# Last feed-forward block: normalisation split between ScalarE and VectorE changed, last tile in four quarters

## The diff under test

In the last block ScalarE normalises both halves of tiles 0 to 6, as two operations of 1,024 columns; VectorE no longer normalises these tiles. VectorE takes the shift of a tile after the statistics of the next tile's first half. The last tile's product is computed in four quarters of 512 columns, each with its own PSUM bank, signal, add and statistics, and its normalisation is split at column 1280: VectorE has columns 0 to 1279, ScalarE the rest. The stores follow the same pieces. The helper of the statistics is split into three, and the first normalisation calls them in its old order.

```diff
--- before.py
+++ after.py
@@ -133,6 +133,9 @@
     def p_tile(t, k, n):
         o = (2 * (t % 2) + k) * B
         return P[t // 2][:, o:o + n * B]
+
+    F2_LAST = 2 * (NT * NS - 1)
+    LCUT = 1280
 
     def kvh(u):
         return (u // 2) % G
@@ -304,7 +307,7 @@
                             mm = T.matmul(bank(2 * (c % 2) + hq), w0s[c][:, dc, :], x1T[:, dc, hq * B:(hq + 1) * B],
                                           start=dc == 0, stop=dc == DC - 1)
                     mm.then_inc(f1_mm, 1)
-            for t in range(NT):
+            for t in range(NT - 1 if ns == NS - 1 else NT):
                 for dh in range(2):
                     i = 2 * (NT * ns + t) + dh
                     if i >= 2:
@@ -320,6 +323,12 @@
                             mm = T.matmul(bank(4 + 2 * dh + nb), dg[c][:, t * 128:(t + 1) * 128], w1s[c][:, o:o + B],
                                           start=c == 0, stop=c == NCK - 1)
                     mm.then_inc(f2_mm, 1)
+        for qn in range(4):
+            e.wait_ge(f2_add, F2_LAST - 1 + qn // 2)
+            for c in range(NCK):
+                mm = T.matmul(bank(4 + qn), dg[c][:, Q - 128:Q], w1s[c][:, qn * B:(qn + 1) * B],
+                              start=c == 0, stop=c == NCK - 1)
+            mm.then_inc(f2_mm, 1)
 
     def act(e):
         SC = nc.scalar
@@ -391,11 +400,13 @@
                 SC.activation(dg[c].ap(), PT[c % 2].ap(), AF.Gelu,
                               bias=b0fm[:, ns * NCK + c:ns * NCK + c + 1]).then_inc(gelu, 1)
         for t in range(NT):
-            ln_rstd(NT + t)
-            e.wait_ge(ln_nm, NT + t + 1)
-            e.wait_ge(a_rstd, NT + t + 1)
-            SC.activation(r[t][:, 1024:2048], r[t][:, 1024:2048], AF.Identity, bias=nmr[:, NT + t:NT + t + 1],
-                          scale=rstd[:, NT + t:NT + t + 1]).then_inc(o_act, 1)
+            k = NT + t
+            ln_rstd(k)
+            e.wait_ge(ln_nm, k + 1)
+            e.wait_ge(a_rstd, k + 1)
+            for lo, hi in ((0, 1024), (1024, D)) if t < NT - 1 else ((LCUT, D),):
+                SC.activation(r[t][:, lo:hi], r[t][:, lo:hi], AF.Identity, bias=nmr[:, k:k + 1],
+                              scale=rstd[:, k:k + 1]).then_inc(o_act, 1)
 
     def den_ln(e, u):
         e.wait_ge(den_mm, u + 1)
@@ -484,16 +495,18 @@
         fold(NU - 1)
         normalise(NU - 1)
 
-        def stats(k, t, col):
-            for i in (col // B, col // B + 1):
-                DV.bn_stats(stt[:, t, 6 * i:6 * i + 6], r[t][:, i * B:(i + 1) * B]).then_inc(ln_st, 1)
-            if col:
-                e.wait_ge(ln_st, 2 * (NT + t + 1) if k < NT else 4 * (k + 1))
-                DV.bn_aggr(mv[:, k, :], stt[:, t, :]).then_inc(ln_mv, 1)
-                e.wait_ge(a_rstd, k + 1)
-                e.wait_ge(ln_mv, k + 1)
-                DV.scalar_tensor_tensor(nmr[:, k:k + 1], mv[:, k, 0:1], -1.0, rstd[:, k:k + 1],
-                                        ALU.mult, ALU.mult).then_inc(ln_nm, 1)
+        def stats(t, i):
+            DV.bn_stats(stt[:, t, 6 * i:6 * i + 6], r[t][:, i * B:(i + 1) * B]).then_inc(ln_st, 1)
+
+        def aggr(k):
+            e.wait_ge(ln_st, 2 * (NT + k + 1) if k < NT else 4 * (k + 1))
+            DV.bn_aggr(mv[:, k, :], stt[:, k % NT, :]).then_inc(ln_mv, 1)
+
+        def shift(k):
+            e.wait_ge(a_rstd, k + 1)
+            e.wait_ge(ln_mv, k + 1)
+            DV.scalar_tensor_tensor(nmr[:, k:k + 1], mv[:, k, 0:1], -1.0, rstd[:, k:k + 1],
+                                    ALU.mult, ALU.mult).then_inc(ln_nm, 1)
 
         for j in range(2 * NT):
             p, t = divmod(j, NT)
@@ -503,14 +516,18 @@
                 e.wait_ge(d_r[t], 16)
             DV.tensor_add(half, PT[j % 2].ap(), half).then_inc(r_add, 1)
             e.wait_ge(r_add, j + 1)
-            stats(t, t, p * 1024)
+            stats(t, 2 * p)
+            stats(t, 2 * p + 1)
             if p:
+                aggr(t)
+                shift(t)
                 if t >= 2:
                     e.wait_ge(x_tr, 2 * (t - 1))
                 DV.tensor_scalar(xbf[t % 2].ap(), r[t].ap(), mv[:, t, 0:1], rstd[:, t:t + 1],
                                  ALU.subtract, ALU.mult).then_inc(x_bf, 1)
         for ns in range(NS):
-            for t in range(NT):
+            last = ns == NS - 1
+            for t in range(NT - 1 if last else NT):
                 if ns == 0:
                     e.wait_ge(b1a, t + 1)
                 for dh in range(2):
@@ -520,12 +537,28 @@
                     if ns:
                         e.wait_ge(f2_add, i - 2 * NT + 1)
                     DV.tensor_add(half, half, PT[2 + dh].ap()).then_inc(f2_add, 1)
-                    if ns == NS - 1:
+                    if last:
                         e.wait_ge(f2_add, i + 1)
-                        stats(NT + t, t, dh * 1024)
-                if ns == NS - 1:
-                    DV.tensor_scalar(r[t][:, 0:1024], r[t][:, 0:1024], mv[:, NT + t, 0:1], rstd[:, NT + t:NT + t + 1],
-                                     ALU.subtract, ALU.mult).then_inc(o_dve, 1)
+                        stats(t, 2 * dh)
+                        stats(t, 2 * dh + 1)
+                        if t and dh == 0:
+                            shift(NT + t - 1)
+                if last:
+                    aggr(NT + t)
+        t, k = NT - 1, 2 * NT - 1
+        for qn in range(4):
+            quarter = r[t][:, qn * B:(qn + 1) * B]
+            e.wait_ge(f2_mm, F2_LAST + qn + 1)
+            e.wait_ge(f2_add, F2_LAST - 2 * NT + 2)
+            DV.tensor_add(quarter, quarter, bank(4 + qn)).then_inc(f2_add, 1)
+            e.wait_ge(f2_add, F2_LAST + qn + 1)
+            stats(t, qn)
+            if qn == 0:
+                shift(k - 1)
+        aggr(k)
+        shift(k)
+        DV.tensor_scalar(r[t][:, 0:LCUT], r[t][:, 0:LCUT], mv[:, k, 0:1], rstd[:, k:k + 1],
+                         ALU.subtract, ALU.mult).then_inc(o_dve, 1)
 
     def pool(e):
         GP = nc.gpsimd
@@ -595,10 +628,15 @@
         e.wait_ge(wo_mm, 2 * NT)
         SY.dma_start(out=b1b.ap(), in_=b1f.partition_broadcast(128)).then_inc(d_b1, 16)
         for t in range(NT):
-            e.wait_ge(o_dve, t + 1)
-            SY.dma_start(out=out[t * 128:(t + 1) * 128, 0:1024], in_=r[t][:, 0:1024]).then_inc(d_out, 16)
-            e.wait_ge(o_act, t + 1)
-            SY.dma_start(out=out[t * 128:(t + 1) * 128, 1024:2048], in_=r[t][:, 1024:2048]).then_inc(d_out, 16)
+            row = out[t * 128:(t + 1) * 128, :]
+            for k in range(2):
+                if t < NT - 1:
+                    e.wait_ge(o_act, 2 * t + k + 1)
+                    lo, hi = k * 1024, (k + 1) * 1024
+                else:
+                    e.wait_ge(*((o_dve, 1) if k == 0 else (o_act, 2 * NT - 1)))
+                    lo, hi = ((0, LCUT), (LCUT, D))[k]
+                SY.dma_start(out=row[:, lo:hi], in_=r[t][:, lo:hi]).then_inc(d_out, 16)
         e.wait_ge(d_out, 16 * 2 * NT)
 
     with nc.Block() as block:
```

## The computation

```python
# x: (4, 2048, 2048); 16 query heads, 4 key/value heads of 128; hidden size 8192
x = layernorm(x + attention(x, W_q, W_k, W_v, W_o))       # over the last axis
D = gelu(x.astype(float16) @ W0.T + bias0)                # 8192 wide
E = D.astype(float16) @ W1.T + bias1                      # 2048 wide
x = layernorm(x + E)
# layernorm(v) = (v - mean(v)) / sqrt(var(v) + 1e-5)
```

## Baseline

| quantity | value |
|---|---|
| time, median of 3 runs | 1510.16 us (1508.25 to 1535.27) |
| profiled execution, its own time | 1509.09 us |
| its span, slowest core (core 2) | 1507.6 us (cores 1503.5 to 1507.6) |
| PE busy | 1460.8 us, 97% |
| DVE busy | 585.9 us, 39% |
| ACT busy | 439.1 us, 29% |
| chain that ended last, by engine | PE 90%, DVE 3%, DMA 2%, issue 2% |
| store of half a tile, issue to landing | 3.0 us (median of 16) |

### Profiler output for the unedited kernel

The page is one execution under the profiler, slowest core; times in us unless marked ns, Lnnn a source line. Parts: engine busy times, 40 slices in busy tenths (PEclk is TensorE's granted clock), DMA queues, the critical chain, the costliest instruction groups (busy, mean ns, idle before and its releaser), DMA issues.

```text
span 1507.6 us, 18011 instructions; the slowest of 8 cores (1503.5 to 1507.6 us)
## 1 busy us (share of the span) xinstructions
PE 1460.8 (97%) x6712; PEld 664.4 (44%) x6848; DVE 585.9 (39%) x626; ACT 439.1 (29%) x507; POOL 154.2 (10%) x219
## 2 busy tenths in 40 slices
PE   5799999999999999999999999999999999999997
PEld 2344444444444445444444444444444444444443
DVE  0234889888889445103013013013013023022057
ACT  0010888888889005410110110100100100100122
POOL 7000011000001100740100100100101001001000
PEclk9899999999999999999999999999999999999999
DMA  9960444111114940760750850940930921921513
GB/s 139 164 103 0 84 71 66 20 29 29 23 35 92 220 79 1 140 106 7 125 99 1 134 90 1 148 75 0 157 67 7 169 49 18 170 38 29 84 73 151
DMA packets 42389, 116.59 MB, mean 77 GB/s; under 512 B 4032, under 2 KB 16320, under 8 KB 41152
## 3 DMA queue, kind: packets, MB, share of 16 engines
q0 software_dynamic: 38128, 96.48, 40.3%
q1 hardware_dynamic: 4176, 18.94, 3.4%
HBM read 203.49 MB, written 8.39 MB: 141 GB/s over the span
## 4 chain that ended last, share of the span: by engine, by line
PE 90%; DVE 3%; DMA 2%; issue 2%; POOL 1%; ACT 1%; DVEq 0%; ACTq 0%; POOLq 0%
PE ps L320 26%; PE ps L304 26%; PE ps L191 8%; PE ps L256 7%; PE ps L206 7%; PE ps L230 6%; PE ps L291 4%; PE ps L148 3%; PE ps L152 3%; DMA wks<-wk 2%; DVE r L522 1%; DVE stt L489 1%; PE ps L215 1%; ACT P L345 1%; PE ps L267 0%
## 5 line engine op out<-in xcount | busy, mean ns | idle before, releaser
L320 PE MATMUL ps<-w1s,dg 128*128 128x512 bf16 x2007 | 442.0, 379 | 3.0 <-DVE r L522 0.5
L522 DVE TENSOR_TENSOR r<-r,ps 128x1024 f32<-128x1024 f32 x128 | 156.2, 1221 | 692.8 <-PE ps L320 681.6
L304 PE MATMUL ps<-x1T,w0s 128*128 128x512 bf16 x1757 | 386.1, 379 | 1.9
L320 PEld LDWEIGHTS ps<-w1s,dg 128*128 128x128 bf16 x2048 | 199.9, 98 | 244.0 <-issue 3.7
L345 ACT ACTIVATE P<-ps 128x1024 bf16<-128x1024 f32 x256 | 261.0, 1024 | 37.7 <-PE ps L206 32.3
L391 ACT ACTIVATE dg<-ps,b0fm 128x1024 bf16<-128x1024 f32 x56 | 62.3, 1113 | 711.6 <-PE ps L304 700.1
L304 PEld LDWEIGHTS ps<-x1T,w0s 128*128 128x128 bf16 x1792 | 175.3, 98 | 211.4
L206 PE MATMUL ps<-qr,kv 128*128 128x512 bf16 x510 | 151.7, 379 | 2.1 <-ACT P L345 1.8
L191 PE MATMUL ps<-xq,wqs 128*128 128x512 bf16 x512 | 149.8, 379 | 1.5
L230 PE MATMUL ps<-P,kv 128*128 128x512 bf16 x482 | 145.8, 379 | 0.8 <-ACT P L345 0.7
L206 PEld LDWEIGHTS ps<-qr,kv 128*128 128x128 bf16 x512 | 49.6, 98 | 64.1 <-issue 5.8
(11 more groups left out here) (60 smaller groups left out, 709.8 us busy)
## 6 DMA issues: line engine op xcount, KB each, us to landing
w0s<-w POOLq DMA_DIRECT2D x64, 512.0 KB, 14.3
w1s<-w POOLq DMA_DIRECT2D x64, 512.0 KB, 17.9
wqs<-wq POOLq DMA_DIRECT2D x16, 512.0 KB, 5.7
r<-xn SPq DMA_DIRECT2D x8, 1024.0 KB, 8.5
out<-r SPq DMA_DIRECT2D x16, 512.0 KB, 3.0
xo<-xT POOLq DMA_DIRECT2D x8, 512.0 KB, 57.7
woA<-wo POOLq DMA_DIRECT2D x16, 256.0 KB, 6.0
woB<-wo POOLq DMA_DIRECT2D x8, 512.0 KB, 18.7
```

Source lines behind the costliest of these rows:

```text
L304: mm = T.matmul(bank(2 * (c % 2) + hq), w0s[c][:, dc, :], x1T[:, dc, hq * B:(hq + 1) * B], start=dc == 0, stop=dc == DC - 1)
L320: mm = T.matmul(bank(4 + 2 * dh + nb), dg[c][:, t * 128:(t + 1) * 128], w1s[c][:, o:o + B], start=c == 0, stop=c == NCK - 1)
L522: DV.tensor_add(half, half, PT[2 + dh].ap()).then_inc(f2_add, 1)
```

## Forecast, written ahead of the run

TensorE was taken to bound nearly all of the span, VectorE the last 65 us. A last aggregate 3.4 us earlier plus 0.2 us from ScalarE's smaller final part took 3.6 from about 1509.2: 1505.7 us, range 1502.5 to 1509.5.

## On the chip

Run time went up by 1.5%.

| quantity | before | changed kernel |
|---|---|---|
| time, median of 7 runs | 1510.01 us (1507.96 to 1536.08) | 1532.01 us (1530.9 to 1736.43) |
| ratio, 95% interval | | 1.0148 (1.0135 to 1.016) |
| profiled execution, its own time | 1509.09 us | 1530.9 us |
| its span, slowest core | 1507.6 us | 1529.4 us |
| spans of the other cores | 1503.5 to 1507.0 us | 1528.2 us on core 3; 1501.4 to 1503.8 us on the other six |

What follows compares the result with a forecast made beforehand.

Steps and rivals of the forecast that it cites:

- its first sentence: Whole span: nearly all is TensorE's, its work stays as it is, and the change acts on the last 65 us alone.
- within 2%: Whole kernel: changed time within 2% of the time before, chance 0.98; faster or slower by over 2%, 0.01 each.
- 2.9 us behind TensorE at the last add: Last block before the change: sixteenth half could be added at 1495.5, was added at 1498.40 without a wait.
- 3.4 us earlier: Last block: last aggregate of the statistics at 1497.7 instead of 1501.10, a gain of 3.4 us.
- the quarter of the last tile: Last tile on VectorE: each quarter's add and statistics, with gaps, 1.5 us; four take 6.0 us, plus 0.1 for the shift.
- the tile before, whose second half: Last tile but one: second half added at 1488.6; its add, statistics and aggregate last until about 1491.6.
- VectorE ends the block: Last tile: TensorE's last quarter is ready by 1495.5, so VectorE still ends it, last aggregate at 1497.7.
- 0.2 us more: End of the span: ScalarE's smaller final part may give 0.2 us, the second store going out nearly behind the first.
- The total, 3.6 us: Whole kernel: some 3.6 us of about 1509.2 go, giving 1505.7 us, 0.2% faster.
- The strongest way to the other side: Last tile: slow quarters and a 640 KB store landing later use up the 3.6 us, giving 1510.5 us; no separate chance.

## Afterwards

### Why the prediction was right or wrong

The main cause of the measured 1532.01 us against 1510.01 us is not in the last block: a pair of cores computed with TensorE at a granted clock of 0.81 from about 54 to 210 us, in the projections and the beginning of attention, and came to the last block 27 us after core 0 of the same execution. On core 2, the slowest in both profiles, the whole difference adds up: it began the adds of the last block 25.6 us later than before (1469.29 against 1443.71), took 3.8 us less from there to the last aggregate of the statistics, and as long from there to the end (6.53 against 6.50), so its span grew by 21.8 us (1529.4 against 1507.6). What set off the low clock is open. It is not shown to be the change's doing. The same kernel, measured twice more, had the low clock in 1 of 11 and 0 of 11 executions and took 0.9978 (0.9968 to 0.9988) and 0.9976 (0.9966 to 0.9985) of the time of the kernel before, which itself had it in 8 of 27 and 2 of 14. Over all measurements it came to 8 of 29 executions of the changed kernel and 12 of 48 of the kernel before (two of the 12 judged by their times alone). The diff has nothing that runs before the last block, but for a helper of the first normalisation that is split in three and called in its old order.

The step of the prediction that failed is its first sentence, that the change leaves TensorE's work as it is and only the last 65 us need a sum. That is right of the work; as a forecast of the time it took one clock for granted in the first 1,440 us, and put the time of this part at no change; the runs showed it 26 us longer on the two cores with the low clock. The range, 1502.5 to 1509.5 us, left no room for an execution like that of 1535.27 us, which stood among the three times of the kernel before, 25 to 27 us above the others: about the size of such a stretch at 0.81, though no clock is on record for that execution. That the change stayed within 2%, to which the prediction gave 0.98, is no merit of its sum: the 1.5% measured come from the clock.

Point by point, the rest:

- VectorE was said to be 2.9 us behind TensorE at the last add, and to catch up once it no longer normalises and waits for ScalarE. Right: with only ScalarE's part of the change (it normalises tiles 0 to 6 whole, and the last tile keeps its two halves) the stretch from first add to last aggregate fell from 57.38 to 54.51 us, 2.87 us, and every add waits for TensorE again.
- The last aggregate was forecast 3.4 us earlier; counted from the first add it came 3.80 us earlier (53.58 against 57.38 us, the same to 0.02 us on all eight cores and in three profiled executions). The term that was too large is the quarter of the last tile, its add and statistics on VectorE: 1.5 us each was taken, and the four with the shift took 5.80 us (1489.73 to 1495.53) instead of 6.1; add and statistics of 512 columns cost 0.67 and 0.69 us and follow each other closely. The other 0.1 us is the tile before, whose second half took 2.89 us (1486.84 to 1489.73) instead of 3.0.
- With only the last tile cut in four quarters, and the normalisation left as before, the block is 0.5 us longer (57.89 us), while on top of ScalarE's part the quarters make it 0.93 us shorter (53.58 against 54.51). The launches fit that without proving it: 1506.5 us with ScalarE's part, 1505.98 and 1505.53 us with both, with ratios whose intervals overlap. As long as VectorE is late, cutting its work finer only makes the work longer (the last tile's adds and statistics take 5.7 us in quarters, 5.2 us in halves); once it waits for TensorE, a finer cut lets three quarters of the last tile be added before TensorE's end. The quarters still run without idle time up to the aggregate, so VectorE ends the block, as forecast.
- 0.2 us more were hoped for from ScalarE's smaller last part. They did not come: from last aggregate to the end of a core's span it took 6.18 to 6.50 us before and, when the changed kernel was measured again, 6.46 to 6.61 us, the third time 6.48 to 7.63 us. Its last store, of 384 KB, landed at least 3.6 us after its issue, where the stores before took 3.0 us.
- The total, 3.6 us, was nearly right where no core had the low clock: medians of 1505.95 (10 executions) and 1505.53 us (11) against 1509.16 (19) and 1508.99 us (12), 3.2 and 3.5 us less, near the 1505.7 us that were predicted. That it fits so well is in part luck, as two misses nearly cancel: the block gave 0.4 us more than forecast, and the end, from which 0.2 us were hoped for, gave nothing.

The strongest way to the other side that the prediction named, slow quarters and a late store of 640 KB, was not what happened (the quarters were faster than taken, and that store landed in 2.9 to 3.1 us when the kernel was measured again); a clock that differs between cores was no rival in it at all.

### What to carry to other kernels

Before a difference is explained by the change, look at span and granted clock of every core: if the clock differs in a part that the change doesn't touch, measure again, several times and among executions of the kernel before, and take the time of the changed stretch itself from the trace, where here it was the same to 0.02 us on every core. One outlying time among those of the kernel before is a warning that such a stretch may exist, and a range that leaves it out may be too narrow; here these stretches cost from about 20 to 300 us. And of two helpful edits the one that removes the lag comes first: in the traces of the last block, cutting the last tile finer lost 0.5 us while VectorE was late, and won 0.9 us when it no longer was.

### What the runs showed of the hardware

TensorE's clock had a level between 1.2 and 2.4 GHz. From 54 to 210 us core 2 was granted 0.81 in every part of 5 to 20 us, and its matmuls were evenly longer, not a mixture of two lengths. The matmuls of L155 that read the tiles `xo`, cores 0 and 2 of the same execution of the changed kernel (count, shortest, median and longest in ns):

```profile
L155 PE MATMUL ps<-xo,wks x125: 379/379/379, 100.1 to 141.3; 128*128 128x512 bf16 x125
```
```profile
L155 PE MATMUL ps<-xo,wks x128: 435/437/438, 109.4 to 159.6; 128*128 128x512 bf16 x128
```

In other executions all four cores of a die had it, longest in one of 1811.40 us (a mean of 0.812 on cores 0 to 3, and 0.994 to 0.996 on cores 4 to 7); in no execution with clocks on record did both dies have it. Whether this is that limiter no run here shows. Before it fell, TensorE had been working and waiting for loads by turns on all cores alike (36 to 54 us: 10.63 us busy on core 2, 9.67 us on core 0).

The stores at the end landed later where the two cores of a pair (0 and 1, 2 and 3, and so on) ended close together. In the changed kernel's first profile the last aggregates of cores 0 and 1 were 0.18 us apart (1495.53 and 1495.71), and it took 7.67 and 7.89 us from there to the end of their spans; with 1.16 us between them, cores 6 and 7 took 6.49 and 6.55 us. With only ScalarE's part of the change cores 4 to 7, 0.34 us apart in each pair, took 7.37 to 7.65 us. Where the line lies can't be read: 0.79 us apart, a pair took 7.42 and 7.63 us in the third measurement of the changed kernel, and 0.81 us apart another took 6.71 and 6.80 us with only ScalarE's part. That fits two cores sharing the way to memory, which no run tested.
